# A two-layer attention and feed-forward kernel: three small moves in TensorE's order (one product earlier, one transpose later, four filler products removed)

**Profile.** How to read it: one execution, slowest core, us unless ns; L and a number is a source line. 1 busy time by engine, 2 the same in 40 slices (tenths; PEclk the granted TensorE clock), 3 DMA queues, 4 the chain that set the end, 5 groups by cost and what they waited for, 6 DMA issues and landing times.

```text
span 144.7 us, 3015 instructions; the slowest of 8 cores (143.0 to 144.7 us)
## 1 busy us (share of the span) xinstructions
PE 131.1 (91%) x1026; PEld 113.5 (78%) x1026; DVE 104.6 (72%) x272; ACT 92.9 (64%) x258; POOL 51.6 (36%) x108
## 2 busy tenths in 40 slices
PE   0698789999989989999998999999999998999891
PEld 0686446777889489898996889999999988989870
DVE  6629786976845958968856388988797796814881
ACT  4673974676899958889131468864766476756361
POOL 5580469798447634480001111322112322301000
PEclk9999999999999999999999999999999999999999
DMA  3869999999799700000000000000000000000002
GB/s 90 169 143 278 218 303 295 361 256 326 254 347 315 306 39 0 0 5 0 0 0 2 5 0 2 0 0 5 0 0 0 5 0 0 2 7 0 0 0 73
DMA packets 2847, 13.75 MB, mean 95 GB/s; under 512 B 784, under 2 KB 1552, under 8 KB 2192
## 3 DMA queue, kind: packets, MB, share of 16 engines
q1 hardware_dynamic: 2416, 13.55, 31.4%
q10 hardware_dynamic: 416, 0.02, 0.2%
HBM read 13.30 MB, written 0.26 MB: 94 GB/s over the span
## 4 chain that ended last, share of the span: by engine, by line
PE 69%; DVE 14%; ACT 8%; issue 3%; DMA 2%; POOL 0%; SPq 0%; DVEq 0%; ACTq 0%
PE bank L1445 9%; PE bank L1483 8%; PE bank L1114 5%; PE bank L1456 5%; PE bank L1097 4%; PE bank L1474 4%; PE bank L594 4%; PE bank L1031 3%; ACT hidden L1189 3%; PE bank L572 3%; DMA ctx<-in_ctx 2%; PE bank L561 2%; PE bank L1465 2%; PE bank L385 2%; PE bank L1374 2%
## 5 line engine op out<-in xcount | busy, mean ns | idle before, releaser
L1558 POOL TENSOR_TENSOR vision_probs<-vision_probs,vision_den 128x256 f32<-128x256 f32 x16 | 9.8, 610 | 29.9 <-DVE vision_den L1585 29.9
L1445 PEld LDWEIGHTS bank<-xt,vis 128*128 128x128 f32 x128 | 16.5, 191 | 1.7 <-ACT queries L1506 0.8
L1445 PE MATMUL bank<-xt,vis 128*128 128x128 f32 x128 | 17.0, 276 | 0.0
L1483 PE MATMUL bank<-vis,vision_mixed_t 128*128 128x256 f32 x64 | 16.3, 379 | 0.0
L1519 ACT ACTIVATE vision_probs<-vision_scores,vision_top 128x129 f32<-128x129 f32 x32 | 12.5, 394 | 2.5 <-DVE vision_top L1580 2.4
L378 POOL TENSOR_TENSOR ln_rstd<-ln_var,minus_half 128x1 f32<-128x1 f32 x6 | 3.4, 573 | 29.1 <-DVE ln_var L364 29.1
L946 DVE TENSOR_REDUCE top<-bank 128x4 f32<-128x512 f32 x16 | 10.9, 687 | 3.8 <-PE bank L572 3.7
L1483 PEld LDWEIGHTS bank<-vis,vision_mixed_t 128*128 128x128 f32 x64 | 12.2, 190 | 1.6
L1512 ACT ACTIVATE vision_mixed_t<-bank 128x256 f32<-128x256 f32 x16 | 6.1, 381 | 10.2 <-PE bank L1474 10.2
L688 ACT ACTIVATE probs_hi<-bank 128x512 f16<-128x512 f32 x16 | 9.6, 600 | 4.6 <-PE bank L594 4.6
L1189 ACT ACTIVATE hidden<-bank,bias 128x128 f32<-128x128 f32 x42 | 11.5, 392 | 1.6 <-PE bank L1097 1.5
(11 more groups left out here) (206 smaller groups left out, 333.6 us busy)
## 6 DMA issues: line engine op xcount, KB each, us to landing
vis<-in_vis SPq DMA_DIRECT2D x1, 4096.0 KB, 33.9
gated_raw<-in_gated SPq DMA_DIRECT2D x1, 3072.0 KB, 18.0
moe<-in_moe SPq DMA_DIRECT2D x2, 1344.0 KB, 13.3
vis<-in_vis SPq DMA_DIRECT2D x1, 1024.0 KB, 12.1
front<-in_front SPq DMA_DIRECT2D x3, 256.0 KB, 5.4
moe<-in_moe SPq DMA_DIRECT2D x1, 520.0 KB, 14.7
rows<-in_rows SPq DMA_DIRECT2D x1, 388.0 KB, 21.8
x<-in_x SPq DMA_DIRECT2D x1, 256.0 KB, 3.6
```

The costliest lines, as they stand in the source:

```text
L1445: last = pe.matmul(o[:, r * P:(r + 1) * P], self.weight("wq", k * H1 + g * REP + r, P), self.xt[b][:, k * P:(k + 1) * P], start=k == 0, st ...
L1483: last = pe.matmul(o[:, 0:D], self.zt[s % self.NT][:, r * P:(r + 1) * P], self.weight("wo", g * REP + r, D), start=g == 0 and r == 0, stop ...
L1558: pool.tensor_tensor(p, p, self.den[:, s, :].unsqueeze(2).to_broadcast([P, REP, P]), ALU.mult).then_inc(sem("attention_ready"), 1)
```

**Old kernel.**

- time, median of 3: 146.35 us (146.3 to 146.48)
- the profiled execution: 146.49 us, span 144.7 us on the slowest core (core 1), cores 143.0 to 144.7
- TensorE (PE) busy: 131.1 us, 91% of the span
- VectorE (DVE): 104.6 us, 72%
- ScalarE (ACT): 92.9 us, 64%
- GpSimd (POOL): 51.6 us, 36%
- granted TensorE clock: mean 0.998 of full speed on core 1, 0.996 to 1.0 on the eight
- chain that ended last: PE 69%, DVE 14%, ACT 8%, issue 3%, DMA 2%

**Reference program.**

```python
x = x + _L0_xattn_ref(_layernorm(x), ctx, pos, pos, ...)   # 32 heads, rope
x = x + _L0_ffn_ref(_layernorm(x), ...)                    # 8 experts, top 2, shared expert, core
x = x + _L1_xattn_ref(_layernorm(x), ctx, mask, ...)       # 16 heads, 8 key heads
x = x + _L1_ffn_ref(_layernorm(x), ...)                    # gated, fp8 operands
return x

# _L0_ffn_ref
out = out + acc * gate[..., k:k + 1]
out = out + 0.1 * (shared expert)
out = out @ up_w + up_b
out = out + (_gelu(x) @ core_w + core_b)

# _L1_ffn_ref
gate_value = gelu(_qdot(x, w_gating[0]))
outputs = _qdot(gate_value * _qdot(x, w_gating[1]), w_linear)
```

**Modification.** The up-projection of batch 0 moves one output group forward, from behind group 4 of batch 1 to behind group 3. On VectorE the residual of batch 0 moves one gather forward with it, the variance comes before gather 5 instead of behind it, and the normalization before gather 7. The third x of batch 0 is turned, and copied out by ScalarE, in half turn 15 instead of 14; its variance and normalization stay. The four ones products between batch 1's last turn and its gate products are left out.

```diff
-    IDLE_TURNED, ACC_TURNED, UP = 7, 2, 4
+    IDLE_TURNED, ACC_TURNED, UP = 7, 2, 3
...
-        for i in range(5):
+        for i in range(4):
             self.gather(dve, 1, i)
         self.residual(dve, 0)
+        self.gather(dve, 1, 4)
+        norm_variance(dve, t, t.x[2], 0)
         self.gather(dve, 1, 5)
-        norm_variance(dve, t, t.x[2], 0)
         self.gather(dve, 1, 6)
+        norm_apply(dve, t, t.x[2], t.xn[2], 0, sem("ln2_ready"))
         self.gather(dve, 1, 7)
-        norm_apply(dve, t, t.x[2], t.xn[2], 0, sem("ln2_ready"))
         self.gather(dve, 1, 8)
...
-    THIRD_RESIDUAL, THIRD_NORM, THIRD_TURNED, THIRD_COPIED = 13, 14, 14, 14
+    THIRD_RESIDUAL, THIRD_NORM, THIRD_TURNED, THIRD_COPIED = 13, 14, 15, 15
...
-    NORM_FILL, GATE_FILL = 10, 4
+    NORM_FILL = 10
...
         warm(pe, t, self.NORM_FILL)
         self.turn_x(pe, 1)
-        warm(pe, t, self.GATE_FILL)
         for i in range(self.BLOCKS):
```

**After the run.** New time over old: 0.9943, so faster.

The changed kernel takes 145.67 us against 146.35 us, medians of 7 runs each; the ratio is 0.9943 with a 95% interval of 0.9923 to 0.9964, so 0.8 us faster (0.5 to 1.1). Two of the seven executions of each kernel took 163.8 to 164.8 us, in the changed kernel because two cores ran at a granted clock of 0.83, and the ratio leaves them out. The profiled execution took 145.68 us with a span of 143.9 us on its slowest core, core 3.

What follows compares the result with a forecast made beforehand. The prediction took TensorE to bound the kernel where the change acts; 0.15 + 0.5 + 0.35 = 1.0 us off 146.35 us gave 145.35 us, range 144.9 to 146.1.

Steps and rivals of the forecast that it cites:

- The third x: Half turn 14: TensorE's 0.45 us wait goes in full, about 0.5 us gained; the transpose's 0.41 us stay.
- The up-projection: Batch 0's turn to batch 1's turn: 0.15 us gained, normalized x 0.2 to 0.3 us earlier, last gather only about 0.1.
- The four ones products: Before the gate products: these start some 0.35 us earlier, as the ones products occupy TensorE until 136.04 us.
- The granted clock: Around the last turn: falling to its lower level would cost about 2 us, time 147.3 us; chance of slower 0.07.
- The sum: Whole kernel: 0.15 + 0.5 + 0.35 = 1.0 us off 146.35 us.

**Why the prediction was right, and which terms were off.**

The kernel became faster, 145.67 us against 146.35, ratio 0.9943 (0.9923 to 0.9964), where 145.35 us and a gain of 1.0 us were forecast. **The main cause is one wait of TensorE that is gone**: before, TensorE stood in the attention's fifteenth half turn (s == 14) for batch 0's third normalized x. With the transpose put one half turn later, and nothing else changed, the kernel took 145.86 us (ratio 0.9951) and the stretch from batch 1's up-projection to the ones products was 50.93 us instead of 51.57. With the transpose left where it was, but reading data that was ready, it took 145.67 us (ratio 0.994) and 50.93 us again. It is the wait that cost 0.64 us, not the place.

- **The third x, said to give about 0.5 us: right in kind, measured 0.64.** The wait vanished and did not come back: in the changed kernel the profile lists no wait of TensorE between 118 us and the ones products at 131.33 us, so TensorE sets the pace to the end of the projections. The size is larger than the 0.45 us of idle time in the row, because that is counted from the end of the record before it, and the profile models that end. The four records of the projection have a length of 1.03 us, but in a stream the next products start 0.87 us behind their first (118.24 to 119.11 us with ready data). Before, the projection started at 118.31 and the transposes at 119.79 us, 1.48 us later: 0.61 us too late rather than 0.45. The Trainium skill, Perfetto Trace Analysis, section "Tensor Engine Instruction (MATMUL, LD_WEIGHTS)", says that the end the profiler gives a TensorE instruction is computed from its size and an SBUF delay, not observed on the array; the trace agrees: length and start of the next differ by these 0.16 us. The transposes were said to stay with 0.41 us, the length of their row; in a stream they cost 0.22 us (122.11 to 122.33 us), and before 0.24 us (119.79 to 120.03), which makes the 0.61 us 0.63.
- **The up-projection, said to give 0.15 us: measured 0.08, alone and in the whole.** The mechanism was the one named: VectorE's work is the same, and its last gather holds TensorE. The normalized x came more than foreseen: the transpose of the second x started 0.44 us earlier behind the turn of batch 0's sum (5.44 us behind it instead of 5.88), and the wait ahead of it fell from 0.65 to 0.22 us. But TensorE then stood 0.25 us for the last gather, and the turn of batch 1's sum came 0.66 us behind that transpose instead of 0.30, so 0.44 - 0.36 = 0.08 us were left. The last gather ended 6.05 us behind the turn of batch 0's sum instead of 6.12: VectorE's wait for output group 4 did not go, but moved from ahead of the residual (0.54 us before) to behind it (0.50 us), as the group now stands behind the up-projection on TensorE. With this move alone the kernel took 146.36 us, ratio 0.9998 (0.9983 to 1.0014).
- **The four ones products, said to give 0.35 us: measured 0.24, mis-sized for the same reason as the third x.** The prediction took the end of the ones products' record, 136.04 us, for the start of the gate products. That end is modelled too; the gate products' own record starts at 135.87 us, so 0.17 us of the 0.35 was never there. In return the signal of ScalarE's copy, for which the sum allowed 0.13 us, took 0.06 us (copy's end at 135.00 us in the changed kernel, gate products at 135.06). The gate products can start at 0.89 us behind the turn, and started at 1.14 us before: 0.25 us. With these products alone left out the kernel took 146.37 us, ratio 0.9986 (0.9972 to 0.9999), and the stretch from the first ones product behind the attention to the last add 9.90 us against 10.14. With two of the four put back into the changed kernel it was 9.90 us still.
- **The granted clock, named as the way to a slower kernel, did not fall.** It is 1.00 of full speed, the 2.4 GHz level, from 133 to 138 us on all cores, both in the changed kernel and with the four products alone left out, though TensorE stands still twice there, 0.45 us ahead of the last turn and 0.47 us ahead of the gate products. The ten ones products ahead of the last turn stayed in every kernel, so nothing here shows the clock after a longer standstill.
- **The sum.** In the profiles the three terms are 0.08 + 0.64 + 0.24 = 0.96 us, close to the 1.0 forecast, because the errors of +0.07, -0.14 and +0.11 us nearly cancel; that the sum was this close is luck in the sizes, while the place of each gain was the one named. The span fell by 0.80 us only, since its slowest core reached the first changed place 0.16 us later than the slowest core before. Nothing changed ahead of it, and cores of the same profile differ there by up to 1.6 us, so this is taken for the noise of the start.

**What to carry to other kernels.**

Size a TensorE wait by the starts of records: take from the gap between two starts the gap that the same pair has where TensorE runs in a stream. An idle time or a length that rests on the modelled end of a product is wrong by the overlap, here 0.16 to 0.17 us: it made a wait look shorter and the filler products look longer than they were. When the order of a bottleneck's work is moved to end one wait, look for the next signal that it needs: taking 0.44 us from the transpose's start gave 0.08 us, since the last gather came right behind it.

Products that only fill a wait were free here as long as they ended before the signal that the next real product waits for (two of them), and only what went beyond it cost time (0.24 us with four).

**What was not expected of the hardware.**

TensorE paid nothing that could be seen for starting from a standstill: from the start of the gate products to ScalarE's taking up their first result it was 0.65 us in a stream before and 0.65 us after a gap of 0.47 us (135.06 to 135.71 in the changed kernel). Also, stretches of 6, 10 and 51 us within the kernel agree to 0.02 us over the eight cores of a profile, while the time at which a core reaches them varies by 1.6 us. What limits the comparison of whole times lies at the start: before the change, TensorE's first transposes, which wait for a load from memory, start between 4.45 and 4.91 us on the eight cores, and the first transposes of L561 between 11.45 and 13.10 us, so the whole spread is there by 13 us. What widens it in between was not tested.
